# A decoder layer in fp32: softmax denominators inverted through block transposes, mask rows loaded from another queue, repeated waits dropped, a new order of steps

## The edit

Four things are changed together.

1. The `pv` step on VectorE. Before, it adds the two halves' sums into one tile (224 columns), shuffles that by 16 partitions, and takes the reciprocal of all 224 columns, though each sum stands there 16 times. Now it transposes the PSUM tile (448 columns) in blocks of 32 by 32, so that the 16 copies come to lie side by side, takes the reciprocal of one column per block and half (14 columns), and transposes these back, each repeated 16 times (224 columns). ScalarE's copy of the lower heads takes one half of the columns instead of both. Where a `pv` step has only one kind of attention (8 of 20), the transposes still handle the full width.
2. The mask rows of the keys are sent by SyncE in place of ScalarE: two transfers for each batch, at fixed places among SyncE's other waits and loads.
3. Each engine's waits in the list go through `first_wait`, which leaves out a wait on a count that the engine has waited for before.
4. ORDER is a new list of the same steps.

```diff
 ORDER = (
-    "aqk*2 as aw av at as av ay aqk ck at ab ax as ck cq at cv av as ay cv qk cm ay cm ck aqk qk ab cm av cm ax qk cm*2 cq ck sh as qk cm at "
-    "cv cm tk ex ab cv tk ex*2 qk ex cm av cm sh qk cm tk cm ay ex*2 ax tk qk ex*2 cm*2 pv ab pv ck sh ck cy tk qk ex*2 cm cq cv at cb cv cm "
+    "aqk*2 as aw at aqk as av cv ay ab at av cv ay ck ax as ck as cq cv aqk qk ab at cm av ax qk cm*2 cv cm cq qk ay ck cm sh ck cm cv tk qk "
+    "ex ab ex av cm*2 cv ax tk ex qk ex cm*2 av sh qk cm tk at ex cm ex aqk as sh tk ex qk ex cm*2 pv*2 qk at cm ck*2 cm ay as cy sh tk ex cv "
...
-        lower_heads = take(2 * 2 * 2 * S).rearrange("p (r k h s) -> p r k h s", r=2, k=2, h=2)
-        head_rows, head_sums, row_sums = [take(2 * S).rearrange("p (k s) -> p k s", k=2) for _ in range(3)]
+        lower_heads = take(2 * 2 * S).rearrange("p (r k s) -> p r k s", r=2, k=2)
+        head_rows, recip_rows = [take(2 * S).rearrange("p (k s) -> p k s", k=2) for _ in range(2)]
+        sums_T = take(2 * 2 * S)
+        recips_T = take(2 * 2 * S // (2 * HD)).rearrange("p (b h) -> p b h", h=2)
...
+        def first_wait(engine):
+
+            waited = {}
+
+            def after(sem, count):
+                if waited.get(sem, 0) >= count:
+                    return
+                waited[sem] = count
+                engine.wait_ge(sem, count)
+            return after
...
+            def place_mask(u):
+
+                sp.wait_ge(*out_read("ck", C * u + C - 1))
+                for p in range(2):
+                    sp.dma_start(keysT[HD * (1 - p) + 1:128:2 * HD, u % 2, :, p], mask[u:u + 1].unsqueeze(1).to_broadcast([HG, C, KX]))\
+                        .then_inc(mask_in[u % 2], 16)
...
             sp.dma_start(v_bias[:, 1], vb[1:2].to_broadcast([128, D])).then_inc(v_bias_late_in, 16)
+            place_mask(0)
             sp.wait_ge(*out_read("ax", 0))
...
             for u in range(2, B):
 
+                place_mask(u - 1)
                 sp.wait_ge(out_full, 1 + max(OUT["ck", C * (u - 1) - 1], OUT["cv", KC * (u - 1) - 1]))
                 sp.dma_start(context[:, u % 2], ctxT[u]).then_inc(ctx_in[u % 2], 16)
...
                     load_expert(0)
+            place_mask(B - 1)
             move_x1(B - 1)
...
                 elif stage == "pv":
                     src = full(slot)[:, 0:4 * S].rearrange("p (k h s) -> p k h s", k=2, h=2)
...
-                    link(v.scalar_tensor_tensor(row_sums[:, ks], src[:, ks, 1], hmask[:, 0:1], lower_heads[:, i % 2, ks, 0], ALU.mult, ALU.add))
-                    v.scalar_tensor_tensor(head_rows[:, ks], src[:, ks, 0], hmask[:, 0:1], lower_heads[:, i % 2, ks, 1], ALU.mult, ALU.add)\
+                    both = src[:, ks].rearrange("p k h s -> p h k s")
+                    if len(halves(i)) == 1:
+                        both = both.to_broadcast([128, 2, 2, S])
+                    link(v.transpose(sums_T[:, :], both))
+                    v.scalar_tensor_tensor(head_rows[:, ks], src[:, ks, 0], hmask[:, 0:1], lower_heads[:, i % 2, ks], ALU.mult, ALU.add)\
                         .then_inc(dve_read, 1)
                     linked()
-                    link(v.stream_shuffle(head_sums[:, ks], row_sums[:, ks], SWAPPED))
+                    link(v.reciprocal(recips_T.rearrange("p b h -> p h b"), sums_T[:, HD:HD + 2 * (2 * S - HD)].rearrange("p (h x) -> p h x", h=2)[:, :, 0::2 * HD]))
                     linked()
-                    link(v.reciprocal(head_sums[:, ks], head_sums[:, ks]))
+                    link(v.transpose(recip_rows, recips_T.unsqueeze(3).to_broadcast([128, 2 * S // (2 * HD), 2, HD])))
...
-                    v.tensor_tensor(OT[:, ks, i % C], head_rows[:, ks], head_sums[:, ks], ALU.mult).then_inc(heads_ready, 1)
+                    v.tensor_tensor(OT[:, ks, i % C], head_rows[:, ks], recip_rows[:, ks], ALU.mult).then_inc(heads_ready, 1)
...
@block.scalar
                 elif stage == "ck":
...
-                    if m == C - 1:
-                        act.wait_ge(*out_read("ck", i))
-                        for p in range(2):
-                            act.dma_start(keysT[HD * (1 - p) + 1:128:2 * HD, u % 2, :, p], mask[u:u + 1].unsqueeze(1).to_broadcast([HG, C, KX]))\
-                                .then_inc(mask_in[u % 2], 16)
...
-                    a.activation(lower_heads[:, i % 2, ks], src[:, ks], ACT.Copy, scale=hmask[:, 1:2]).then_inc(lower_ready, 1)
+                    a.activation(lower_heads[:, i % 2, ks], src[:, ks, 1], ACT.Copy, scale=hmask[:, 1:2]).then_inc(lower_ready, 1)
```

More of the change, by code:

```diff
@@ L559, in _ @@
         def _(pe):
+            pe_after = first_wait(pe)
             mm = nc.tensor.matmul
@@ L661, in _ @@
                     if i == 0:
-                        pe.wait_ge(w_third, 16)
-                    pe.wait_ge((x_first_in, x_second_in, x_early_in, x_early_in)[i] if i < 4 else x_late_in, 16)
-                    pe.wait_ge(*out_read("aw", 0, C - 1))
+                        pe_after(w_third, 16)
+                    pe_after((x_first_in, x_second_in, x_early_in, x_early_in)[i] if i < 4 else x_late_in, 16)
+                    pe_after(*out_read("aw", 0, C - 1))
                     project_rows(slot, xT_sb[:, i], W["W3"])
                 elif stage == "aw":
-                    pe.wait_ge(w_third, 16)
-                    pe.wait_ge(consts_in, 16)
+                    pe_after(w_third, 16)
+                    pe_after(consts_in, 16)
                     for m in range(C):
@@ L696, in _ @@
                     dst = out_slot(slot)
-                    pe.wait_ge(*out_read("at", i))
-                    pe.wait_ge(*out_read("av", i))
+                    pe_after(*out_read("at", i))
+                    pe_after(*out_read("av", i))
                     mm(dst[0:S, 0:D], probsTA[0:S, i % 2], va[0:S, i % 2], start=True, stop=True).then_inc(out_full, 1)
@@ L702, in _ @@
                     if i == 0:
-                        pe.wait_ge(w_out if kind == "c" else w_self, 16)
-                    pe.wait_ge(heads_ready, h + 1)
+                        pe_after(w_out if kind == "c" else w_self, 16)
+                    pe_after(heads_ready, h + 1)
                     project_rows(slot, src, W[w])
@@ L714, in _ @@
                     if u == 0:
-                        pe.wait_ge(w_cross, 16)
-                    pe.wait_ge(ctx_in[u % 2], 16 * (u // 2 + 1))
+                        pe_after(w_cross, 16)
+                    pe_after(ctx_in[u % 2], 16 * (u // 2 + 1))
                     project_keys(slot, m, context[:, u % 2])
@@ L725, in _ @@
                     if i == 0:
-                        pe.wait_ge(w_query, 16)
-                    pe.wait_ge(*out_read("ax", i))
+                        pe_after(w_query, 16)
+                    pe_after(*out_read("ax", i))
                     project_T(slot, W["cq"], x1T[:, i % 4])
@@ L730, in _ @@
                     if i == 0:
-                        pe.wait_ge(w_self, 16)
-                    pe.wait_ge(*out_read("cx", i))
+                        pe_after(w_self, 16)
+                    pe_after(*out_read("cx", i))
                     for q, w in enumerate(("sq", "sk")):
@@ L743, in _ @@
                         u, g, m, p = group(i)
-                        pe.wait_ge(*out_read("cq", u))
-                        pe.wait_ge(*out_read("ck", C * u + C - 1))
-                        pe.wait_ge(mask_in[u % 2], 32 * (u // 2 + 1))
+                        pe_after(*out_read("cq", u))
+                        pe_after(*out_read("ck", C * u + C - 1))
+                        pe_after(mask_in[u % 2], 32 * (u // 2 + 1))
                         for j in range(HG):
@@ L798, in _ @@
                         if q == 0:
-                            pe.wait_ge(w_ffn, 64)
-                        pe.wait_ge(*out_read("sx", min(blocks[-1] + 1, B - 1)))
+                            pe_after(w_ffn, 64)
+                        pe_after(*out_read("sx", min(blocks[-1] + 1, B - 1)))
                     dst = out_slot(slot)
@@ L823, in _ @@
                 elif stage == "rk":
-                    pe.wait_ge(picked, i + 1)
+                    pe_after(picked, i + 1)
                     dst = out_slot(slot)
@@ L846, in _ @@
                     if f == 0:
-                        pe.wait_ge(moe_in[t], 16)
-                        pe.wait_ge(t_xT_ready, EARLY if t else 1)
+                        pe_after(moe_in[t], 16)
+                        pe_after(t_xT_ready, EARLY if t else 1)
                     first_layer(t, (f,))
@@ L928, in _ @@
         def _(dve):
+            dve_after = first_wait(dve)
             v = nc.vector
@@ L962, in full @@
             def full(n):
-                dve.wait_ge(out_full, n + 1)
+                dve_after(out_full, n + 1)
                 return bank[SLOT_BANK[n]]
@@ L1129, in _ @@
                     kf = OPENED["f2", i]
-                    dve.wait_ge(rstd_ready, kf + 1)
+                    dve_after(rstd_ready, kf + 1)
                     k = open_norm(stage, i)
```

(34 more changed lines are left out.)

167 lines of the change are left out of this document (83 added, 84 removed), and 20 rows, old and new, of the table ORDER.

## The computation

```python
def _mha(x, ctx, mask, qw, qb, kw, kb, vw, vb):
    q, k, v = _split_heads(x @ qw + qb), _split_heads(ctx @ kw + kb), _split_heads(ctx @ vw + vb)
    scores = jnp.einsum('bqhd,bkhd->bhqk', q, k) / np.sqrt(D // H) + mask
    probs = jax.nn.softmax(scores, axis=-1)
    return jnp.einsum('bhqk,bkhd->bqhd', probs, v).reshape(x.shape[0], x.shape[1], D)
...
x = _layernorm(x + attn(x))                          # one head of 256, 112 keys
ca = _mha(x, ctx, mask, ...)                         # 375 keys
x1 = layernorm(ca @ co_w + co_b + x) * g + be
sa = _mha(x1, x1, None, ...)                         # 112 keys
x2 = layernorm(sa @ so_w + so_b + x1) * g + be
x3 = layernorm(gelu(x2 @ fi_w + fi_b) @ fo_w + fo_b + x2) * g + be
expert = argmax(x3 @ centroids.T)                    # one expert of eight for each token
out = layernorm(x3_attn_input + mix(alpha, expert_mlp(x3), x3))
```

## Baseline

| | |
|---|---|
| time, median of 3 runs | 421.84 us (420.99 to 425.1) |
| the profiled execution | 423.78 us, span 422.0 us, granted clock 0.977 |
| TensorE (PE) busy | 373.7 us, 89% of the span |
| VectorE (DVE) busy | 287.2 us, 68% |
| ScalarE (ACT) busy | 160.1 us, 38% |
| GpSimd (POOL) busy | 119.3 us, 28% |
| chain that ended last | PE 62%, DVE 17%, DMA 7%, issue 6%, ACT 3%, POOL 3% |

### Profiler output for the unedited kernel

How to read it: one execution, slowest core, us unless ns; L and a number is a source line. 1 busy time by engine, 2 the same in 40 slices (tenths; PEclk the granted TensorE clock), 3 DMA queues, 4 the chain that set the end, 5 groups by cost and what they waited for, 6 DMA issues and landing times.

```text
span 422.0 us, 10665 instructions
## 1 busy us (share of the span) xinstructions
PE 373.7 (89%) x4142; PEld 302.4 (72%) x4142; DVE 287.2 (68%) x791; ACT 160.1 (38%) x339; POOL 119.3 (28%) x225
## 2 busy tenths in 40 slices
PE   8989979999998798987988997988999899759992
PEld 8865657788676586665766776867889798649762
DVE  6468677887988989958868767578864575215431
ACT  1232543437154363365265262463613142222220
POOL 5322123021122052220201240322528227514322
PEclk9999999999999999999899999899999699998998
DMA  7940703002030021600000000784001309999300
GB/s 235 326 141 2 237 6 99 2 17 88 2 99 3 3 66 49 238 24 2 23 4 11 3 15 0 286 336 194 33 2 52 125 27 330 426 425 430 124 14 30
DMA packets 13445, 47.77 MB, mean 113 GB/s; under 512 B 1984, under 2 KB 7840, under 8 KB 11472
## 3 DMA queue, kind: packets, MB, share of 16 engines
q1 hardware_dynamic: 11232, 34.23, 23.4%
q0 software_dynamic: 1824, 12.35, 7.1%
q10 hardware_dynamic: 336, 0.45, 0.4%
HBM read 40.29 MB, written 4.91 MB: 107 GB/s over the span
## 4 chain that ended last, share of the span: by engine, by line
PE 62%; DVE 17%; DMA 7%; issue 6%; ACT 3%; POOL 3%; ACTq 1%; DVEq 0%; POOLq 0%
PE banks L598 9%; PE banks L771 6%; DMA arena<-x_slots 6%; PE banks L584 5%; PE banks L749 5%; DVE arena L1070 5%; PE banks L612 4%; PE banks L791 4%; PE banks L804 4%; PE banks L623 4%; DVE arena L1124 4%; PE banks L814 3%; PE banks L657 3%; PE banks L591 3%; PE banks L777 2%
## 5 line engine op out<-in xcount | busy, mean ns | idle before, releaser
L1124 DVE TENSOR_REDUCE arena<-banks 112x2 f32<-112x750 f32 (+1 forms) x128 | 77.7, 658 | 21.5 <-PE banks L755 16.3
L1408 ACT ACTIVATE arena<-banks 125x896 f32<-125x896 f32 (+2 forms) x80 | 57.5, 766 | 44.9 <-PE banks L777 35.9
L598 PE MATMUL banks<-arena 128*112 128x256 f32 (+1 forms) x224 | 60.0, 397 | 4.8 <-DVE arena L1075 4.0
L1510 POOL TENSOR_TENSOR vareps<-meanvar,scal 112x1 f32<-112x1 f32 (+1 forms) x47 | 10.2, 218 | 178.1 <-DVE meanvar L999 168.8
L598 PEld LDWEIGHTS banks<-arena 128*112 128x112 f32 (+1 forms) x224 | 38.0, 186 | 15.2 <-DVE arena L1075 6.0
L1455 ACT ACTIVATE arena<-banks,consts 128x128 f32<-128x128 f32 x64 | 18.2, 370 | 46.7 <-PE banks L612 46.7
L771 PEld LDWEIGHTS banks<-arena 32*125 32x125 f32 x768 | 24.3, 183 | 14.9 <-issue 7.0
L749 PE MATMUL banks<-arena 32*112 32x375 f32 x256 | 29.1, 520 | 6.1 <-DMA arena<-mask 1.6
L771 PE MATMUL banks<-arena 32*125 32x112 f32 x768 | 29.5, 282 | 5.5 <-ACT arena L1408 1.5
L612 PE MATMUL banks<-arena 128*128 128x128 f32 x256 | 32.8, 287 | 0.9 <-issue 0.9
L612 PEld LDWEIGHTS banks<-arena 128*128 128x128 f32 x256 | 31.6, 201 | 1.7 <-issue 1.5
(11 more groups left out here) (194 smaller groups left out, 636.5 us busy)
## 6 DMA issues: line engine op xcount, KB each, us to landing
arena<-moe SPq DMA_DIRECT2D x8, 2048.0 KB, 11.5
arena<-ctxT SPq DMA_DIRECT2D x8, 375.0 KB, 3.4
x_slots<-arena SPq DMA_DIRECT2D x8, 130.0 KB, 2.5
arena<-x_slots SPq DMA_DIRECT2D x8, 130.0 KB, 9.0
arena<-weights SPq DMA_DIRECT2D x2, 512.0 KB, 6.5
arena<-rows SPq DMA_DIRECT2D x1, 1024.0 KB, 12.0
arena<-weights SPq DMA_DIRECT2D x1, 1024.0 KB, 5.5
arena<-fi SPq DMA_DIRECT2D x2, 512.0 KB, 4.8
```

Source lines behind the costliest of these rows:

```text
L598: last = mm(dst[0:rows, 0:D], src[:, k], w[:, k], start=k == 0, stop=k == C - 1)
L1124: last = v.tensor_reduce(negmax[0:S, n // 2 % 2, kind, at:at + 2 * HD + 1:2 * HD], half_scores(visit, half)[0:S, :, read], AX.X, ALU.max, ...
L1408: a.activation(probsT[0:used, lo:hi, n % RT, 2 * half:2 * half + 2], half_scores(visit, half)[0:used, :, lo * S:hi * S].rearrange("p j (b ...
```

## A guess before measuring

TensorE, busy 373.68 us of 422, was taken to set the time; 4 us (heads' path), 3 us (VectorE earlier elsewhere) and 2 us (masks and waits) made 9 us of its 30.3 us idle: 412.5 us, between 402 and 421.5.

## Measured

The changed kernel took 386.06 us (384.15 to 386.89), the kernel before 421.41 us beside it: a ratio of 0.918, 95% interval 0.911 to 0.924. That is 35.4 us less; 412.5 had been forecast, 402 at the least. Measured again later it took 385.29 us, 0.909 (0.903 to 0.915). Times are medians of all runs, and the ratios leave out slow runs, those about 1.5% or more above the fastest of their kernel.

What follows compares the result with a forecast made beforehand.

Steps and rivals of the forecast that it cites:

- the 4 + 3 us given to them: Shorter denominators in the attention stages: about 4 us from the heads' path, 3 us from VectorE being earlier elsewhere.
- given 2 us together: Masks and waits in the attention stages: about 2 us of TensorE's idle time gained.
- What the new operations cost: VectorE's denominator steps: two transposes and a 14-column reciprocal take 26 us instead of 40.5; VectorE loses about 14.5 us.
- What this is worth to TensorE: Output projection's waits for the heads, 4.0 us: about 4 us gained there, 3 us from VectorE being earlier elsewhere.
- VectorE as the engine that paces the stage: Attention stages: VectorE feeds TensorE and is busy 247.7 of 325 us, with little room left.
- Waits: Fewer waits should shorten part of TensorE's spread idle; counted within 2 us for masks and waits.
- Masks: TensorE's mask wait on the path is 1.6 us; its gain counted within 2 us for masks and waits.
- the rival: Masks late in SyncE's queue, consumers close behind producers: 1.5 us more TensorE idle per batch, about 426 us; slower, chance 0.13.
- The order: The new order should shorten part of TensorE's spread idle in the attention stages; no size of its own given.
- A fixed busy time and an untouched tail: TensorE stays busy 373.68 us; the expert tail's 16.4 us idle is untouched, so gains come from 30.3 us in attention.

## Afterwards

### Why the prediction was wrong

The direction was right and the size was not: 9 us of gain were forecast, 35.4 us came (421.4 to 386.1 us; the written 412.5 us is 0.3 us below what 9 us off 421.84 give). The main cause is that TensorE waited for VectorE in far more places than the one that was priced. It waited 26.2 us for VectorE in all before and 4.3 us after, by the traces; the prediction counted the 4.0 us of it that name the heads, the finished output of a `pv` step. So the shorter denominators were worth 10 to 16 us by the medians and not the 4 + 3 us given to them. The three other parts, given 2 us together, were worth 5 to 11 us (order), 7 to 9 (waits) and 3 to 6 (masks). Put into the old kernel alone, the new denominators made it 406.5 us, the new order 411.0, the waits left out 412.9 and the masks by SyncE 416.2, each from 422.1. (Put back into the changed kernel, the first three cost less by the ratios to the kernel beside them: 7 to 10, 2 to 5 and 4 to 7 us.)

- **What the new operations cost: right.** Two transposes and a short reciprocal were put at 26 us in place of 40.5; they measured 25.8, and VectorE's busy time fell by 14.3 us (14.5 forecast).
- **What this is worth to TensorE: the step that failed.** It was read from the lines in which TensorE waits for the heads by name, 4.0 us in all, and 3 us were added for VectorE being earlier elsewhere. But where two `pv` steps stand in a row they held VectorE for 6.8 us (4.1 us after), and behind them in VectorE's program stand the row maxima, which free the PSUM banks that TensorE's next scores go to. The delay therefore reached TensorE under that name as well: it waited 8.7 us for the maxima in the old kernel, 2.5 us with the new denominators alone, and 7.1 us again with useless work laid behind these, which gives VectorE its time back and leaves the heads early. With 14.2 us of such work behind the multiplication the changed kernel took 395.6 us, though TensorE waited only 0.3 us for the heads; with the old denominators put back, 396.3 us.
- **VectorE as the engine that paces the stage: right only for this place.** The prediction spoke of VectorE's busy share, 247.7 of 325 us. The same 14.2 us laid behind the value projections gave 387.2 us, 1 to 4 us more than the changed kernel in place of 8 to 12. Moving 10.3 us of query projections to ScalarE gave nothing that can be told (421.4 against 422.9 us in the old kernel, 388.0 against 385.3 in the new one), but added about as much to ScalarE. The busy share doesn't say which of VectorE's time counts; what TensorE needs next behind it does. The maxima account for part of it: with the work behind the denominators TensorE's waits for VectorE grew by 5.6 us, 2.4 of them for the maxima.
- **Waits: mis-sized.** A wait whose count has long been reached was taken as nearly free. The 473 that were left out gave 9.2 us alone, about 19 ns each on average, and putting them back cost 4 to 7 us. The old kernel without those of TensorE alone took 414.9 us, without those of the three other engines alone 418.5 us, from 423.9.
- **Masks: mis-sized, and the rival did not come.** The named wait for the mask was 1.6 us, but ScalarE's issue of the first pair also took 1.7 us, and the first scores started 2.1 us earlier without it; the lead grew to 3.7 us within the first two batches, and one later pair, which held ScalarE for 1.14 us, cost TensorE another 1.3 us. The rival put masks in SyncE's queue so late that they cost 1.5 us in each batch (which makes 424.5 us and not the 426 written); in the changed kernel TensorE waits for no mask.
- **The order: no term of its own.** It gave 11.1 us alone and 2 to 5 us beside the other parts. Its mark is TensorE's wait for the rows of the expert tiles that VectorE scales: 8.1 us in the old kernel, 6.7 us in the changed one with the old order put back, none wherever the new order stands. VectorE itself waited 19.4 us for the loads of these rows before and 1.6 us after. With the other parts in place the gain shows only behind the attention stages: with the old order the last row maximum started 2.3 us earlier than with the new one, but the feed-forward network's last residual addition on VectorE 7.5 us later.
- **A fixed busy time and an untouched tail: wrong in both.** All gain was to come out of 30.3 us of TensorE's idle time in the attention stages; 21.2 us came out of the long stretch of 20 to 310 us (20 to 285 after). From the feed-forward network's last addition to the end it took 91.2 us before and 90.6 after, so its length did stay. What fills it did not: the last 77 us held 16.4 us of idle time and hold 9.4 us, as the wait for the expert tiles' rows is gone. And TensorE's busy time, taken as given, fell by 8.8 us (373.7 to 364.9). Why it fell was not split and stays open.

### What to carry to other kernels

When an engine with a fixed program order gets shorter steps, don't price it by the waits that name those steps: look at what stands behind them in the same program, and for whom. Useless work of a known length laid at one place and then at another measures that directly. And look for waits in the part that one leaves out of the sum: a new order can remove them there. Waits that an earlier wait already covers are worth leaving out in a program of many short instructions.

### What was not expected of the hardware

A wait instruction that has nothing to wait for was not free: 473 of them cost 9.2 us in the kernel of 422 us, 464 cost 4 to 7 us in the one of 386 us, and both TensorE's and those of the other engines counted.

Warm-up matmuls, which multiply the identity and whose results nobody reads, took up much of the low-clock time of the changed kernel. By form, first the expert tiles' first layer and the warm-up matmuls of the kernel before, then of the changed one (busy us, mean ns, idle):

```profile
L612 PE MATMUL banks<-arena 128*128 128x128 f32 x256 | 32.8, 287 | 0.9 <-issue 0.9
...
L852 PE MATMUL banks<-ident 128*128 128x128 f32 x40 | 5.5, 285 | 0.0
```

```profile
L635 PE MATMUL banks<-arena 128*128 128x128 f32 x256 | 30.4, 276 | 1.9 <-ACT arena L1462 1.0 <-issue 0.9
...
L875 PE MATMUL banks<-ident 128*128 128x128 f32 x40 | 8.6, 392 | 0.0
```

The median of the first layer's matmuls is 275 ns in both kernels, the longest 582 ns before and 377 ns after: before, a stretch at the lower of the two clocks (1.2 of 2.4 GHz) fell on matmuls that compute, after, mostly on warm-up ones. The granted clock of these stretches is the last but two of the figures, 0.50 before and 0.56 after:

```profile
331.30:334.00 2.70, 2.70 (x15) 2.64 (x15) 2.33 (x8) 0.00 (x0) 0.79 (x2) 0.50 0.47 194
...
300.00:309.00 9.00, 8.56 (x43) 8.32 (x41) 4.50 (x29) 0.81 (x4) 2.98 (x6) 0.56 0.44 167
```

How much low clock there is changes from run to run of one kernel: one execution of the changed kernel took 381.9 us at a mean granted clock of 0.996, another 386.2 us at 0.980.
